# Casting the two feed-forward weights to bf16 scratch in DRAM ahead of their loads

**Profile.** One profiled execution on the slowest core, in us unless ns is written; L12 is line 12 of the kernel. 1 busy time (PEld: TensorE's weight loads), 2 busy tenths in 40 slices (PEclk: granted clock), 3 DMA queues, 4 the chain that ended last, 5 costly groups with the idle time before them and its releaser, 6 DMA issues.

```text
span 3544.3 us, 27483 instructions; the slowest of 8 cores (3526.2 to 3544.3 us)
## 1 busy us (share of the span) xinstructions
PE 2125.7 (60%) x8086; PEld 819.5 (23%) x8086; DVE 1282.7 (36%) x2436; ACT 1153.9 (33%) x1961; POOL 28.0 (1%) x104
## 2 busy tenths in 40 slices
PE   2021787777578777740656666656567656665674
PEld 2000233332123333210212222222122222222221
DVE  0000223113322311230653635626536356264462
ACT  0035000112200011220762735717537266174471
POOL 0000000000000000010000000000000000000000
PEclk9975899788789987875878878878688787787886
DMA  9957210003721000369011010020100200101101
GB/s 108 124 130 167 42 24 1 1 1 113 184 36 24 1 0 0 107 170 162 1 31 53 1 54 30 12 71 1 50 34 1 63 21 18 66 1 54 36 1 65
DMA packets 195070, 182.29 MB, mean 51 GB/s; under 512 B 156390, under 2 KB 156518, under 8 KB 193386
## 3 DMA queue, kind: packets, MB, share of 16 engines
q1 hardware_dynamic: 170540, 105.03, 12.3%
q0 software_dynamic: 5952, 33.56, 7.2%
q10 hardware_dynamic: 18432, 41.95, 3.2%
HBM read 134.36 MB, written 58.72 MB: 54 GB/s over the span
## 4 chain that ended last, share of the span: by engine, by line
PE 40%; ACT 18%; DVE 14%; issue 8%; DMA 8%; another core or an unknown queue 7%; SPq 3%; ACTq 1%; DVEq 1%; POOL 0%; POOLq 0%
PE pf L795 8%; PE pf L919 7%; PE pf L479 7%; PE pf L621 4%; DMA ys<-fX 4%; ACT yt L870 4%; PE pf L514 4%; PE pf L563 3%; ACT hs0f L842 3%; PE pf L883 3%; ACT hs1f L842 3%; SPq L262 2%; DMA xst<-xs 2%; DVE hs0f L853 2%
## 5 line engine op out<-in xcount | busy, mean ns | idle before, releaser
L795 PE MATMUL pf<-z2cm,w1b 128*128 128x512 bf16 x2048 | 619.8, 459 | 564.6 <-ACT hs1f L808 226.1
L795 PEld LDWEIGHTS pf<-z2cm,w1b 128*128 128x128 bf16 x2048 | 209.2, 110 | 946.9 <-issue 817.4
L883 PE MATMUL pf<-w2b,yt 128*128 128x512 bf16 x1024 | 321.6, 445 | 113.3 <-ACT yt L870 113.3
L919 PE MATMUL pf<-w2b,yt 128*128 128x512 bf16 x1024 | 249.1, 405 | 108.4 <-DVE fY1I L944 108.4
L808 ACT ACTIVATE hs0f<-pf,st_b1adj 128x512 f32<-128x512 f32 x128 | 85.5, 668 | 570.8 <-DVE fX L949 466.4
L479 PE MATMUL pf<-W1q,xcm 128*128 128x512 bf16 x1024 | 235.9, 384 | 49.3 <-DVE xcm L460 49.3
L580 ACT ACT_TABLE_LOAD x2 | 2.6, 1283 | 630.6 <-DVE mbc L572 630.6
L944 DVE CAST fY1I<-pf 128x512 int32<-128x512 f32 x64 | 44.3, 692 | 439.5 <-PE pf L928 268.1
L883 PEld LDWEIGHTS pf<-w2b,yt 128*128 128x128 bf16 x1024 | 114.1, 114 | 306.7 <-issue 237.3
L660 PE MATMUL pf<-pwT,acm 128*128 128x512 bf16 x512 | 145.8, 436 | 58.8 <-DVE x1t L686 56.1
L621 PE MATMUL pf<-vcm,Wt 128*128 128x512 bf16 x512 | 154.2, 475 | 17.0 <-DVE Wt L609 17.0
(11 more groups left out here) (127 smaller groups left out, 2515.8 us busy)
## 6 DMA issues: line engine op xcount, KB each, us to landing
xst<-xs SPq DMA_DIRECT2D x64, 512.0 KB, 3.7
x1b<-x1scr SPq DMA_DIRECT2D x64, 512.0 KB, 3.8
x1scr<-x1t ACTq DMA_DIRECT2D x32, 512.0 KB, 3.4
ys<-fX ACTq DMA_DIRECT2D x64, 256.0 KB, 3.4
x16scr<-xs POOLq DMA_DIRECT2D x2, 4096.0 KB, 62.3
z2scr<-z2t ACTq DMA_DIRECT2D x32, 256.0 KB, 2.1
w1b<-w POOLq DMA_DIRECT2D x8, 1024.0 KB, 30.3
w2b<-w POOLq DMA_DIRECT2D x8, 1024.0 KB, 74.9
```

Of the source, the lines that this page charges most:

```text
L795: t.matmul(pf[:, off:off + 512], w1b[:, j, 128 * ft:128 * (ft + 1)], z2cm[:, j, :], start=(j == 0), stop=(j == ND - 1)))
L883: t.matmul(pf[:, off2:off2 + 512], yt[:, ftw, 128 * tt:128 * (tt + 1)], w2b[:, ftw, 0:512], start=(ftw == 0), stop=False))
L919: t.matmul(pf[:, off:off + 512], yt[:, ft, 128 * tt:128 * (tt + 1)], w2b[:, ft, 512:1024], start=(ft == 0), stop=False))
```

**Old kernel.**

| what | value |
|---|---|
| median of 3 runs | 3543.01 us (3542.31 to 3646.35) |
| profiled execution, its own time | 3546.28 us |
| its span, slowest core | 3544.3 us |
| TensorE busy | 2125.7 us (60%) |
| VectorE / ScalarE busy | 1282.7 us (36%) / 1153.9 us (33%) |
| GpSimd's DMA queue (q0) | 33.56 MB, 7.2% of 16 engines' span |
| HBM read / written | 134.36 MB / 58.72 MB |
| issues of `w1b` and `w2b` | 1577.3 to 1587.0 us |

**Task.**

```python
def ffn(x, w1, b1, w2, b2):
    h = jnp.einsum('bsd,df->bsf', x, w1) + b1
    h = float2fix(h, 8)                      # round to multiples of 2^-8
    h = pwlin_gelu_basic(h, 8, 8)
    h = float2fix(h, 8)
    out = jnp.einsum('bsf,fd->bsd', h, w2) + b2
    return float2fix(out, 8)

x = x + attn(layernorm(x))
x = x + ffn(layernorm(x), w1, b1, w2, b2)
```

**Modification.** Two new scratch tensors in DRAM hold `w1` and `w2` in bf16. Two casting DMAs on GpSimd's queue fill them. GpSimd issues them after the column sums of the weights on TensorE, at the point of the program behind the row statistics; the wait is on TensorE's counter alone. The 16 loads into SBUF read the scratch tensors in place of the float32 inputs, behind a wait for both casts.

```diff
+    w116scr = nc.dram_tensor("w116scr", [D, FF], BF16, kind="Internal").ap()
+    w216scr = nc.dram_tensor("w216scr", [FF, D], BF16, kind="Internal").ap()
...
+        wait("gpsimd", "cPE", cnt["cPE"])
+        inc("gpsimd", "dCWS", 16, lambda g: g.dma_start(out=w116scr, in_=w1))
+        v_wcast = inc("gpsimd", "dCWS", 16, lambda g: g.dma_start(out=w216scr, in_=w2))
...
         wait("gpsimd", "cPE", v_SlastPE[1])
+        wait("gpsimd", "dCWS", v_wcast)
         v_w1b = 0
         for j in range(ND):
             v_w1b = inc("gpsimd", "dCW", 16,
-                        lambda g, j=j: g.dma_start(out=w1b[:, j, :], in_=w1[128 * j:128 * (j + 1), :]))
+                        lambda g, j=j: g.dma_start(out=w1b[:, j, :], in_=w116scr[128 * j:128 * (j + 1), :]))
         wait("gpsimd", "cPE", v_projpe[1])
         v_w2b = 0
         for jj in range(8):
             v_w2b = inc("gpsimd", "dCW2", 16,
                         lambda g, jj=jj: g.dma_start(
                             out=w2b[:, 4 * jj:4 * (jj + 1), :],
-                            in_=w2[512 * jj:512 * (jj + 1), :].rearrange("(c p) n -> p c n", p=128)))
+                            in_=w216scr[512 * jj:512 * (jj + 1), :].rearrange("(c p) n -> p c n", p=128)))
```

More of the change, by code:

```diff
@@ L189, in build_program @@
                      "dTB0", "dTB1", "dTZ", "dCX0", "dCX1", "dCQ", "dCP",
-                     "dCW", "dCW2", "dZ20", "dZ21", "dX1S0", "dX1S1",
+                     "dCW", "dCW2", "dCWS", "dZ20", "dZ21", "dX1S0", "dX1S1",
                      "dX1L", "dOUT", "cPE", "cDV", "cAC", "cPL"]
```

**Forecast.** The prediction took the DMA engines to bound the weight loads and, beside the casts, the chain of statistics and transposed loads. From 3543 us, less 45 gain, plus 90 hold-up, it forecast 3588 us, range 3525 to 3640.

**Outcome.** New time over old: 1.0274, so slower.

The changed kernel is slower: the ratio of its times to those of the kernel before is 1.0274 (95% interval 1.0256 to 1.0291), about 97 us. In the profiled execution the slowest core is core 3, with 3650.4 us.

A forecast was written before the change was run, and what follows sets the result against it.

The forecast's parts named there:

- The gain of about 45 us: At the weight loads before w2b: reading bf16 takes an estimated 50 to 62 us in place of 101.
- The price of the casts as engine time: DRAM to DRAM at 110 GB/s, the casts' 16.8 MB cost about 153 us of all 16 DMA engines.
- That they meet the statistics loads: The casts start just as the 32 loads of the statistics stage begin, and don't seem to yield to them.
- Their start: The casts were to start when the column sums end, near 211 us.
- the size of the hold-up, 90 us: Statistics stage and transposed loads: the casts push this chain of DMAs back by 90 us.
- the wait for each pair of statistics loads: Statistics stage beside the casts: each pair doubles from 4.46 us, so 16 pairs lose 70 us.
- The prediction's own row: Transposed loads: 18.82 us beside the last cast, 2.83 for the next, read as a sign that casts don't yield.
- 60 us of idle engine time: Statistics and transposed loads use some 0.6 of the engines, leaving about 60 us of slack in 160 us.
- The transposed loads, to which the prediction gave 20 to 40 us: Behind the statistics loads: the transposes lose some 20 to 40 us more while the casts last.
- The rival that the prediction named: Short loads hardly feel the casts, which trail into the Q and K products: 3500 us; no separate chance given.

**Why the prediction was right in its gain and wrong in its cost.**

The main cause of the slowdown: the two casts, issued as the row statistics begin, keep the DMA engines full for 157 us, and the statistics, a chain of 32 short loads with nothing beside it, nearly stand still. On core 7, compared in the traces of before and after, everything up to the loads of the weights came 134.6 us late, while those loads became only 47.0 us shorter. On a second chip, where the kernel before took 3563 us, the casts alone, with the weights still read in float32, made it 143 us slower (one execution). With the same casts moved to the V products of the first sequence, where the DMA engines were idle, it took 3511.9 us, 0.9841 times the kernel before (0.9798 to 0.9885). So the casts cost next to nothing as work, and nearly all by their place.

The gain of about 45 us was right. The prediction read from the trace that the weights arrived at 168 GB/s as written with all DMA engines busy, took 280 to 336 GB/s for the bf16 source, and got 50 to 62 us in place of 101. The loads took 54.3 us, at 304 GB/s.

The price of the casts as engine time was right: 153 us at a full share, from the casts at the start of the kernel that wrote 110 GB/s; they took 157 us. That they meet the statistics loads, and that these wouldn't be spared, was right too. Their start was put too early: GpSimd waits for the last of two groups of column sums, which ends near 236 us, and not for the first, which ends near 211; it issued the casts at 237.2 us, when the first few loads had landed.

The step that failed is the size of the hold-up, 90 us, in two places. The prediction let the wait for each pair of statistics loads double from 4.46 us, so that 16 pairs lose 70 us. In fact a load came every 41.9 us in place of 3.1, thirteen times slower, and on core 7 only five of the 32 first sums started while the casts ran. The prediction's own row pointed that way: the transposed load beside the last cast at the start of the kernel took 18.82 us where the next took 2.83, more than six times as long and not twice. And it counted 60 us of idle engine time as usable by the casts. That idle time lies between the loads; once the loads stand still, it is not used beside the casts but comes back behind them, when 25 loads still have to run at their own pace. The hold-up is then nearly the whole stay of the casts: of their 159 us on core 7 the five loads done beside them would have taken about 16 anyway (5 times 3.1), which leaves 143, and the last sum of the statistics started 142.3 us late. Some 8 us of that were made up by the time of the weight loads, 134.6 us late. By 45 and 135 in place of 45 and 90 the forecast of 3588 us would have been 3633; the kernel took about 3640. The transposed loads, to which the prediction gave 20 to 40 us, lost nothing (52.1 us up to the products of Q and K, and 55.6 before): the casts were over before them.

Why the loads slowed so much is in part argued: the casts are packets of 31 KB as written, 4.3 us each on an engine by the DMA share, and a load has 8 packets on each engine. If one cast packet goes ahead of each, a load takes 8 times 4.3, about 34 us, and its own 3, near the 41.9 that were measured. With the same casts cut into rows that made packets of 8 KB (1.05 us) a load came every 11.8 us, and 8 times 1.05 and 3 make 11.4. With packets of 1 KB (0.16 us) it came every 8.1, where the same rule gives some 4; that rest isn't explained. The Trainium skill has such a rule in the page "DMA: Bandwidth & Descriptors", section "Queues, rings and completion order": each engine takes turns between its queues, a whole packet at a time. The trace agrees with one packet of the profile for a turn at 41.9 and 11.8 us, but not at 8.1; the page's packet typically holds several descriptors, and whether it is what the profile counts as a packet no run here shows. The end of the kernel moved little in both runs: 3648.6 us and some 3638, where an estimated 3661 stands for the uncut casts on that chip, since the engines had the same or more work ahead of the same products. The size of the packets decided how often a load came, not how much had to be done.

The rival that the prediction named, short loads that hardly feel the casts and a time of 3500 us, did not happen at this place; its time is near what the kernel takes with the casts at an idle place.

What also stays open is what bounds a cast from DRAM to DRAM at some 108 GB/s as written with all cores casting at once, the engines or the memory. It wasn't tried.

**What to carry to other kernels.**

Work moved ahead of its use isn't free because the queue that issues it is idle: look in the profile at what shares its DMA engines in that stretch, and put it where their share is near 0 and TensorE has work in SBUF. Where a bulk copy meets a chain of short loads, don't divide the engines by bytes; count the packets of one short load on an engine and multiply by the time of one bulk packet. That fitted here with bulk packets of 31 and 8 KB and fell short by half with 1 KB. Cutting the bulk copy into small rows brings the short loads in sooner, but where the engines are full either way, the end moves little: by an estimated 12 to 23 us here, of the 97 that the change had cost.

**What the runs showed of the hardware.**

A casting copy between contiguous DRAM tensors went in packets of 31 KB as written, 4.3 to 4.6 us on an engine. Beside it a load of 512 KB came every 41.9 us, where one came every 3.1 us without it. The same copy of 16.8 MB took 155 us beside TensorE at work and 157 us beside the loads, so it gave way to the loads hardly at all. In rows of 2 KB read and 1 KB written it cost 10.1 us of all engines for each MB in place of 8.7. Loading bf16 weights in place of float32 with a cast raised the rate as written from 168 to 304 GB/s.
